# Expert tiles in one loop: widths of 256, 384 and 320 columns chosen by registers, and a separate home for the first tile's rows

## The chip, the cores and the metric

The kernel runs on one core of a Trainium2 chip, in one launch. The metric is the device time of the launch in microseconds. The kernel before was timed three times: 393.6, 394.78 and 395.65 us, median 394.78 us. All shares and rows below come from one profiled execution of it.

## The reference

The input is x of shape (2, 256, 32, 32), that is 2048 tokens of 256 channels. The block does, in float32:

```
x = x + conv_attention(ln_over_channels(x))
t = tokens(x)                         # 2048 x 256
xt = ln(t)
gate = softmax(xt @ Wg)               # 8 experts
topv, topi = top_k(gate, 2); topv /= sum(topv) + 1e-6
for e in range(8):
    h  = gelu(xt @ W1[e] + b1[e])     # 256 -> 1024
    ye = h @ W2[e] + b2[e]            # 1024 -> 256
    out += ye * scores[:, e]          # zero where e is not among the token's two
x = x + out
```

The inputs are drawn from a fixed seed. The reference's own top_k on them gives the experts 895, 673, 139, 692, 243, 574, 160 and 720 tokens (4096 in all).

## The kernel before, in words

The launch has two parts. The first, up to about 150 us, normalises, runs the attention, adds its output to x and computes the gates. It is the same in both kernels. The second is the expert layer, a loop over tiles of gathered tokens, and the change is there.

**Blocks and tiles.** An expert's tokens are sorted into blocks of 128; an expert has at least two. That gives 7, 6, 2, 6, 2, 5, 2 and 6 blocks, 36 in all. A tile holds two blocks, and where an expert's count is odd, its first tile holds three (TILE = 384 columns): 17 tiles, of which the first of expert 0 and the first of expert 5 are wide. The registers of every engine get the tile numbers from one word for each expert in `bounds`, which VectorE computes (L1153 to L1187). VectorE also makes from a matmul's table `row_in` and `row_out` (L1191, L1193), the rows that a tile gathers and adds to.

**A tile.** GpSimd gathers three blocks of rows from DRAM into `xg` (L531, always three, for the tile after the next). TensorE transposes them (`turn_x`, L1586), ScalarE copies the transposed x into `x_hi` and VectorE takes the rest `x - x_hi` as `x_lo`; every product is three matmuls, hi times hi, hi times lo and lo times hi (`product3`, L1287 to L1289). Layer 1 (`layer1`, L1608) computes eight pieces of 128 hidden channels over 256 or 384 columns. ScalarE applies gelu (L826, L829), VectorE splits h (L1233), and layer 2 (`layer2`, L1618) takes for each of the eight pieces three matmuls of 256 columns for each block. VectorE adds the bias (`y_sum`, L1252), and in the next tile's first piece scales by the gate (`y_scaled`, L1224); GpSimd adds the rows to the output in DRAM, one indirect DMA for each block (L579).

**What sets the order.** Every engine runs its own list of instructions and meets the others at semaphores. On TensorE four pieces of layer 1 run first, then pieces of layer 2 and layer 1 in turns, then the transposes of the next tile, then the last four pieces of layer 2. The code holds a tile of width 384 and a tile of width 256 for each of two sets of weight buffers, in a loop over pairs of experts. The other engines have the code of each expert written out. GpSimd, for a tile t, waits for the transposes of tile t+1, gathers tile t+2, waits for `y_scaled` of tile t, and issues its adds; `y_scaled` of the next tile waits until these adds have landed, since they read `y_out`. While an expert's first tile runs, ScalarE and VectorE also split the next expert's weights (L840, L1243), and the queue of SyncE loads an expert's weights (L410) once the gather of a certain tile has landed.

**The first tile.** It is gathered before anything is in `xg`. Each of its three blocks has a semaphore, and TensorE transposes each as it lands, the third into other banks:

```
for i in range(WIDE):
    pe.wait_ge(first_gathered[i], 16)
    ...
```

The third block's transposes, its `x_hi` (L851) and its `x_lo` (L1263) come before the first matmul of layer 1. The gather of the second tile waits until the first has been transposed, since both use `xg`.

## Time and profile before

| | |
|---|---|
| timed runs | 393.6, 394.78, 395.65 us, median 394.78 us |
| span of the profiled execution, first to last instruction | 391.8 us |
| TensorE matmul busy | 358.1 us, 91% of the span |
| VectorE / ScalarE / GpSimd busy | 257.1 / 253.7 / 180.8 us |
| chain that ended last | PE 74%, DVE 10%, ACT 5%, issue 4%, POOL 4%, DMA 1% |
| adds to the output (L579) | 36 |
| gathers (L531) | 57, that is 19 times three |

The page gives the span of the profiled execution and no other time of it; what the runs take beyond the span is 394.78 - 391.8 = 3.0 us at the median. PE is TensorE, DVE VectorE, ACT ScalarE, POOL GpSimd. A chain in which PE holds 74% says that in most of the launch the next matmul waited for nothing but the one before it. The busy shares of the other engines are averages over both parts of the launch.

### The profile page before, as it was taken

The page shows a single profiled execution, that of the slowest core. Times are in us where ns is not written, and L with a number is a line of the kernel's source. Part 1 is how long each engine was busy: PE and PEld are TensorE (multiplying, and loading weights), DVE is VectorE, ACT ScalarE, POOL GpSimd, SP SyncE. Part 2 cuts the span into 40 slices and gives each one's busy share as a digit, 9 for nine tenths or more (in the row PEclk, how much of TensorE's full clock was granted, in tenths as well). Part 3 has the DMA queues.
Part 4 walks back from the last instruction along what each step waited for, and adds up shares of the span by engine and source line. Part 5 has one row for each costly group of instructions (what it writes and reads, how often), then busy time and mean ns, then how long its engine had stood idle before and what let it go on. Part 6 is the DMA issues. An engine that isn't in the chain of part 4 may idle for free.

```text
span 391.8 us, 8350 instructions
## 1 busy us (share of the span) xinstructions
PE 358.1 (91%) x2500; PEld 324.4 (83%) x2501; DVE 257.1 (66%) x650; ACT 253.7 (65%) x555; POOL 180.8 (46%) x233
## 2 busy tenths in 40 slices
PE   5989978999999988799999999999999999999950
PEld 4435456888788977799999999999999999999950
DVE  5859378688676899466539556894467764944530
ACT  1496557668666777486559656887568865875520
POOL 5800000002005555505776765777566547756562
PEclk9999999999999968999999999999999999999995
DMA  7810000000003377523833483375733734333342
GB/s 266 281 47 2 0 1 2 0 2 0 0 3 109 119 297 252 195 90 94 234 67 46 107 229 56 59 238 118 224 66 57 228 68 69 55 56 61 51 63 32
DMA packets 22966, 38.63 MB, mean 99 GB/s; under 512 B 2576, under 2 KB 17296, under 8 KB 22800
## 3 DMA queue, kind: packets, MB, share of 16 engines
q1 hardware_dynamic: 14896, 25.41, 19.1%
q0 software_dynamic: 8032, 12.82, 18.4%
q14 instruction: 28, 0.23, 0.2%
q8 instruction: 10, 0.16, 0.2%
HBM read 28.85 MB, written 9.37 MB: 98 GB/s over the span
## 4 chain that ended last, share of the span: by engine, by line
PE 74%; DVE 10%; ACT 5%; issue 4%; POOL 4%; DMA 1%; POOLq 0%; DVEq 0%; ACTq 0%
PE banks L1287 12%; PE banks L1289 12%; PE banks L1288 12%; PE banks L1627 9%; PE banks L1631 9%; PE banks L1629 8%; PE banks L1402 3%; PE banks L1325 3%; PE banks L1586 2%; ACT prob L683 2%; POOL xg L531 1%; DVE expx L924 1%; ACT pt_hi L692 1%; PE banks L1472 1%; DVE hot_q L1087 1%
## 5 line engine op out<-in xcount | busy, mean ns | idle before, releaser
L826 ACT ACTIVATE h_raw<-banks,b1t 128x256 f32<-128x256 f32 (+1 forms) x136 | 68.1, 501 | 64.4 <-PE banks L1289 64.4
L1233 DVE TENSOR_TENSOR h_lo<-h_raw,h_hi 128x256 fp32r<-128x256 f32 (+1 forms) x136 | 58.7, 439 | 65.8 <-ACT h_hi L829 64.6
L1627 PE MATMUL banks<-w_hi,h_hi 128*128 128x256 f32 x288 | 83.0, 288 | 0.5 <-DVE h_lo L1233 0.5
L1631 PE MATMUL banks<-w_hi,h_lo 128*128 128x256 f32 x288 | 81.4, 283 | 0.0
L1629 PE MATMUL banks<-w_lo,h_hi 128*128 128x256 f32 x288 | 81.4, 283 | 0.0
L579 POOL DMA_INDIRECT out_rows<-y_out,idx_out x36 | 65.8, 1827 | 32.5 <-DVE y_out L1224 22.3
L1287 PE MATMUL banks<-x_hi,w_hi 128*128 128x256 f32 (+1 forms) x272 | 79.0, 290 | 0.5 <-DVE x_lo L1263 0.5
L1289 PE MATMUL banks<-x_hi,w_lo 128*128 128x256 f32 (+1 forms) x272 | 78.6, 289 | 0.0
L1288 PE MATMUL banks<-x_lo,w_hi 128*128 128x256 f32 (+1 forms) x272 | 78.6, 289 | 0.0
L531 POOL DMA_INDIRECT xg<-xn_rows,idx_in x57 | 59.3, 1041 | 27.8 <-POOL idx_in L525 16.3
L829 ACT ACTIVATE h_hi<-banks,b1t 128x256 fp32r<-128x256 f32 (+1 forms) x136 | 68.1, 501 | 0.0
L1627 PEld LDWEIGHTS banks<-w_hi,h_hi 128*128 128x128 f32 x288 | 55.1, 191 | 0.9 <-DVE h_lo L1233 0.9
L1629 PEld LDWEIGHTS banks<-w_lo,h_hi 128*128 128x128 f32 x288 | 55.1, 191 | 0.0
L1631 PEld LDWEIGHTS banks<-w_hi,h_lo 128*128 128x128 f32 x288 | 55.1, 191 | 0.0
L1287 PEld LDWEIGHTS banks<-x_hi,w_hi 128*128 128x128 f32 x272 | 52.1, 191 | 0.7 <-issue 0.6
L1288 PEld LDWEIGHTS banks<-x_lo,w_hi 128*128 128x128 f32 x272 | 52.1, 192 | 0.0
L1289 PEld LDWEIGHTS banks<-x_hi,w_lo 128*128 128x128 f32 x272 | 52.0, 191 | 0.0
L483 POOL TENSOR_SCALAR rstd<-x_square 128x4 f32<-128x4 f32 x4 | 1.0, 246 | 100.2 <-ACT xn L712 100.2
L1243 DVE TENSOR_TENSOR w_lo<-w_raw,w_hi 128x512 fp32r<-128x512 f32 x56 | 37.9, 687 | 0.9
L840 ACT ACTIVATE w_hi<-w_raw 128x512 fp32r<-128x512 f32 x56 | 36.5, 674 | 0.0
L692 ACT ACTIVATE pt_hi<-banks 128x512 fp32r<-128x512 f32 x32 | 17.4, 594 | 15.4 <-PE banks L1402 15.4
L954 DVE TENSOR_REDUCE rmax<-banks 128x1 f32<-128x1024 f32 x16 | 19.5, 1221 | 7.7 <-PE banks L1289 7.7
(220 smaller groups left out, 661.4 us busy)
## 6 DMA issues: line engine op xcount, KB each, us to landing
w_raw<-in_w SPq DMA_DIRECT2D x16, 1024.0 KB, 7.9
xn_rows<-xn SPq DMA_DIRECT2D x2, 1056.0 KB, 4.7
x<-in_x_tok SPq DMA_DIRECT2D x4, 512.0 KB, 6.2
out_rows<-x SPq DMA_DIRECT2D x1, 2048.0 KB, 9.3
b2b<-in_b SPq DMA_DIRECT2D x1, 1024.0 KB, 4.8
xg<-xn_rows,idx_in POOLq DMA_INDIRECT x57, 3.3
out_rows<-y_out,idx_out POOLq DMA_INDIRECT x36, 3.9
out_rows<-x POOLq DMA_DIRECT2D x1, 384.0 KB, 3.2
```

Source lines behind the costliest of these rows:

```text
L531: pool.indirect_dma_start(xg[:, i, :], None, xs_d, bass.IndirectOffsetOnAxis(ap=idx_in[:, i:i + 1], axis=0)).then_inc(done, 16)
L579: pool.indirect_dma_start(out_d, bass.IndirectOffsetOnAxis(ap=idx_out[:, i:i + 1], axis=0), y_out[:, i, :], None, compute_op=ALU.add).then ...
L826: act.activation(h_raw[j % RING][:, 0:w], banks[:, j % RING, 0:w], ACT.Gelu, bias=bias)
L829: act.activation(h_hi[:, j, 0:w], banks[:, j % RING, 0:w], ACT.Gelu, bias=bias).then_inc(gelu_done, 1)
L1233: dve.tensor_tensor(h_lo[:, j, 0:w], h_raw[j % RING][:, 0:w], h_hi[:, j, 0:w].bitcast(F32), ALU.subtract).then_inc(h_split, 1)
L1243: dve.tensor_tensor(w_lo[(e + 1) % 2][:, c], w_raw[(e + 1) % 2][:, c], w_hi[(e + 1) % 2][:, c].bitcast(F32), ALU.subtract).then_inc(w_spli ...
L1287: pe.matmul(out, a_hi, b_hi, start=start, stop=False)
L1288: pe.matmul(out, a_hi, b_lo, start=False, stop=False)
L1289: return pe.matmul(out, a_lo, b_hi, start=False, stop=stop)
L1627: pe.matmul(out, h_hi[:, j, r], w_hi[e % 2][:, c], start=j == 0 and i < 2, stop=False, skip_group_check=width == WIDE)
L1629: pe.matmul(out, h_hi[:, j, r], w_lo[e % 2][:, c], start=False, stop=False, skip_group_check=width == WIDE)
L1631: ins = pe.matmul(out, h_lo[:, j, r], w_hi[e % 2][:, c], start=False, stop=j == HJ - 1, skip_group_check=width == WIDE)
```

## The change

An expert with n blocks now gets ceil(n/3) tiles, of three blocks, and as many narrow tiles of two as are needed to come out at n; the narrow ones come first. For the counts above this is 14 tiles: expert 0 has 2, 2 and 3 blocks; 1 has 3, 3; 2 has 2; 3 has 3, 3; 4 has 2; 5 has 2, 3; 6 has 2; 7 has 3, 3. In an expert's last tile, if it is wide and the last block holds at most 64 tokens, layer 1 takes only 320 columns. The tokens in the last blocks number 127, 33, 11, 52, 115, 62, 32 and 80, so this holds for experts 1, 3 and 5.

TensorE's code has one tile instead of two for each set of weight buffers. Each piece of layer 1 chooses among three sets of six matmuls by comparing the tile's number with two registers, and each piece of layer 2 steps over the third block's matmuls by another comparison. The other engines still have a variant of a tile for each width, now four for each expert. ScalarE and VectorE work on 384 columns in a 320 column tile too. The first tile's rows go to `xg_first`, a part of `xn2`, so the gather of the second tile follows at once. The word in `bounds` is finished after `row_in` instead of before it.

```diff
+        xg_first = xn2[:, 0:WIDE, :]
...
-            word = eng.value_load(bounds[0:1, 0, bass.ds(e, 1)], min_val=8, max_val=264 * TMAX + 7)
-            why = "VectorE counts at most TMAX tiles"
-            first = nc.s_assert_within(word // 256, 0, TMAX - 1, skip_runtime_bounds_check_because=why)
-            after = nc.s_assert_within(word % 256 // 8, 1, TMAX, skip_runtime_bounds_check_because=why)
-            return first, after, word % 8 // 4, word % 2, word % 4 // 2
+            word = eng.value_load(bounds[0:1, bass.ds(e, 1)], min_val=1, max_val=WORD_MAX)
+            why = "VectorE counts at most TMAX tiles, and at most two narrow ones in an expert"
+            first = nc.s_assert_within(word // 1024, 0, TMAX - 1, skip_runtime_bounds_check_because=why)
+            after = nc.s_assert_within(word % 1024 // 32 + word % 2, 1, TMAX, skip_runtime_bounds_check_because=why)
+            narrow = nc.s_assert_within(word % 32 // 8, 0, 2, skip_runtime_bounds_check_because=why)
+            return first, after, narrow
...
+            def first_gather():
+
+                pool.tensor_copy(idx_first[:, :], row_in[:, 0, :]).then_inc(idx_in_set, 1)
+                pool.wait_ge(idx_in_set, 1)
+                pool.sem_inc(gathers_begun, 1)
+                for i in range(WIDE):
+                    pool.indirect_dma_start(xg_first[:, i, :], None, xs_d,
+                                            bass.IndirectOffsetOnAxis(ap=idx_first[:, i:i + 1], axis=0)
+                                            ).then_inc(first_gathered[i], 16)
...
-            gather(0)
-            pool.wait_ge(bounds_ready, 2)
-            t0, odd0 = 0, 0
-
-            for i in range(WIDE):
-                pool.wait_ge(first_gathered[i], 16)
-            keep_scores(0)
+            first_gather()
+            gather(1)
+            pool.wait_ge(bounds_ready, 1)
+            t0 = 0
+
+            first_scores()
             move_scores(0)
-            pool.wait_ge(xg_turned, 1)
-            gather(1)
...
-                pool.wait_ge(y_added, block * 16 + 16)
+                pool.wait_ge(y_added, pool.snap(added, min_val=16, max_val=48 * TMAX))
+                pool.sem_inc(adds_landed, 1)
...
+            def first_x_high(narrow):
+
+                with act.If(narrow):
+                    act.wait_ge(xg_turned, 1)
+                    act.activation(x_hi[:, :, 0:2 * P], banks[:, 6:8, 0:2 * P], ACT.Copy).then_inc(xhi_done, 1)
+                with act.Else():
+                    act.wait_ge(first_turned, 1)
+                    act.activation(x_hi[:, :, 0:2 * P], banks[:, 6:8, 0:2 * P], ACT.Copy).then_inc(first_high, 1)
+                    act.wait_ge(xg_turned, 1)
+                    act.activation(x_hi[:, :, 2 * P:], banks[:, 4:6, 0:P], ACT.Copy).then_inc(xhi_done, 1)
...
+                _, t1, narrow = experts[e]
+                with act.If(narrow):
+                    tile(t0, e, 2, True)
+                with act.Else():
                     tile(t0, e, WIDE, True)
-                with act.Else():
-                    tile(t0, e, 2, True)
-                with act.If(more):
-                    with act.Fori(t0 + 1, t1) as t:
-                        tile(t, e, 2, False)
+                with act.If(narrow // 2):
+                    tile(second(t0), e, 2, False)
+                rest = act.snap(t0 + 1 + narrow // 2, max_val=TMAX)
+                with act.If(rest < t1):
+                    with act.Fori(rest, t1) as t:
+                        tile(t, e, WIDE, False)
...
+            meanwhile(dve.tensor_scalar(parts_i[:, 0, :], parts_i[:, 2, :], 43.0, 86.0, ALU.mult, ALU.add), 5)
+            meanwhile(dve.tensor_scalar(parts_i[:, 0, :], parts_i[:, 0, :], 7, None, ALU.logical_shift_right), 6)
+
+            dve.tensor_copy(parts[:, 0, 1:E + 1], parts_i[:, 0, :]).then_inc(dve_step, 1)
+            steps[0] += 1
+            meanwhile(dve.scalar_tensor_tensor(parts[:, 1, 1:E + 1], parts_i[:, 0, :], float(WIDE), parts_i[:, 2, :],
+                                               ALU.mult, ALU.subtract), 7)
...
+            then(dve.tensor_scalar(col_q[:, :], k_f[:, 1:2], col_m[:, :], col_a[:, :], ALU.min, ALU.add))
+            dve.tensor_scalar(place[:, :], iota_r[:, 0:SLOTS], k_f[:, 0:1], col_q[:, :], ALU.subtract, ALU.is_equal
+                              ).then_inc(place_ready, 1)
...
+            dve.tensor_scalar(half_i[:, :], blocks_i[0:1, 0, :], P // 2, None, ALU.bitwise_and).then_inc(dve_step, 1)
...
+            dve.tensor_scalar(trims[:, :], half_i[:, :], 0.0, -31.0, ALU.is_equal, ALU.mult).then_inc(dve_step, 1)
...
             dve.tensor_scalar(row_in[:, :, :], table, -1.0, 0.0, ALU.add, ALU.max).then_inc(slots_ready, 1)
...
+            dve.scalar_tensor_tensor(bounds[:, 0:E], word[:, :], 8.0, steer[:, :], ALU.mult, ALU.add
+                                     ).then_inc(bounds_ready, 1)
...
-            def turn_x(n, turned_whole):
+            def turn_x(n, wide_from, wide_below):
 
                 pe.wait_ge(x_gathered, n * (16 * WIDE))
-                with pe.If(turned_whole == n):
-                    turn_block(2)
+                with pe.If(wide_from <= n):
+                    with pe.If(n < wide_below):
+                        turn_block(2)
                 turn_block(0)
...
+            def first_turn(wide_from):
+
+                first_block(0)
+                with pe.If(wide_from <= 0):
+                    first_block(1).then_inc(first_turned, 1)
+                    keep_busy(2, 0)
+                    first_block(2).then_inc(xg_turned, 1)
+                with pe.Else():
+                    first_block(1).then_inc(xg_turned, 1)
+
+            def layer1(t, e, j, wide_from, short_from):
...
+                def columns(w):
...
+                        c = slice(k * H + j * P, k * H + (j + 1) * P)
+                        ins = product3(banks[:, j % RING, 0:w], w_hi[e % 2][:, c], w_lo[e % 2][:, c],
+                                       x_hi[:, k, 0:w], x_lo[:, k, 0:w], k == 0, k == KC - 1)
+                    ins.then_inc(l1_ready)
...
+                with pe.If(t < wide_from):
+                    columns(2 * P)
+                with pe.Else():
+                    with pe.If(t < short_from):
+                        columns(WIDE * P)
+                    with pe.Else():
+                        columns(WIDE * P - P // 2)
...
+                rows(0)
+                with pe.If(wide_from <= t):
+                    rows(2)
+                rows(1).then_inc(l2_done, 1)
...
+                first, short, narrow = word // 1024, word % 1024 // 32, word % 32 // 8
+                pe.reg_mov(first_tile[n], first)
+                pe.reg_mov(first_wide[n], first + narrow)
+                pe.reg_mov(first_short[n], short)
+                pe.reg_mov(end_tile[n], short + word % 2)
+                pe.reg_mov(wide_end[n], short + word % 2 + word % 4 // 2)
...
-                    with pe.If_ne(is_odd[n], 0):
-                        tile(pe.snap(first_tile[n], min_val=0, max_val=TMAX - 1), e, n, WIDE)
-                    with pe.If_lt(first_narrow[n], end_narrow[n]):
-                        with pe.Fori(first_narrow[n], end_narrow[n]) as t:
-                            tile(t, e, n, 2)
+                    with pe.Fori(first_tile[n], end_tile[n]) as t:
+                        tile(t, e, n)
```

On TensorE, a narrow tile's first piece of layer 1 before; L1655 and L1610 are register operations ahead of two waits:

```order
L1655 ISA
L1610 ISA
L1287 MATMUL banks<-x_hi,w_hi 128x256
L1288 MATMUL banks<-x_lo,w_hi 128x256
L1289 MATMUL banks<-x_hi,w_lo 128x256
L1287 MATMUL banks<-x_hi,w_hi 128x256
L1288 MATMUL banks<-x_lo,w_hi 128x256
L1289 MATMUL banks<-x_hi,w_lo 128x256
L1610 REGISTER_ALU
```

And the fifth piece of a tile now; L1675 compares with the first wide tile, L1678 with the first of 320 columns (whose six matmuls follow the rows shown):

```order
L1675 COMPARE_AND_BRANCH
L1337 MATMUL banks<-x_hi,w_hi 128x256
L1338 MATMUL banks<-x_lo,w_hi 128x256
L1339 MATMUL banks<-x_hi,w_lo 128x256
L1337 MATMUL banks<-x_hi,w_hi 128x256
L1338 MATMUL banks<-x_lo,w_hi 128x256
L1339 MATMUL banks<-x_hi,w_lo 128x256
L1675 UNCONDITIONAL_BRANCH
L1678 COMPARE_AND_BRANCH
L1337 MATMUL banks<-x_hi,w_hi 128x384
L1338 MATMUL banks<-x_lo,w_hi 128x384
L1339 MATMUL banks<-x_hi,w_lo 128x384
```

Six matmuls in a row have become six behind a comparison, a branch behind them, and for wide tiles a second comparison; of the three sets one is executed.

On VectorE, the end of the routing before, from the last column of the table's place to `row_in`:

```order
L1178 TENSOR_SCALAR place<-iota_r,col_q 128x81
L1181 TENSOR_SCALAR many<-parts 1x8
L1182 SCALAR_TENSOR_TENSOR flags<-parts,many 1x8
L1183 SCALAR_TENSOR_TENSOR flags<-parts,flags 1x8
L1184 SCALAR_TENSOR_TENSOR flags<-before,flags 1x8
L1185 SCALAR_TENSOR_TENSOR bounds<-before,flags 1x8
L1187 CAST bounds<-before 1x8
L1191 TENSOR_SCALAR row_in<-banks 128x81
L1192 SCALAR_TENSOR_TENSOR empty<-banks,spare_row 128x81
L1193 SCALAR_TENSOR_TENSOR row_out<-banks,empty 128x81
```

And now, from behind `place`:

```order
L1208 TENSOR_TENSOR wides<-parts 1x8
L1210 TENSOR_SCALAR half_i<-blocks_i 1x8
L1211 SCALAR_TENSOR_TENSOR wide_next<-parts 1x8
L1213 SCALAR_TENSOR_TENSOR word<-before 1x8
L1217 TENSOR_SCALAR trims<-half_i 1x8
L1218 SCALAR_TENSOR_TENSOR word<-word,parts 1x8
L1222 TENSOR_TENSOR trims<-trims,wides 1x8
L1227 TENSOR_SCALAR row_in<-banks 128x81
L1229 SCALAR_TENSOR_TENSOR steer<-wide_next,trims 1x8
L1232 SCALAR_TENSOR_TENSOR empty<-banks,spare_row 128x81
L1233 SCALAR_TENSOR_TENSOR bounds<-word,steer 1x8
L1235 SCALAR_TENSOR_TENSOR row_out<-banks,empty 128x81
```

Between `place` and `row_in` seven operations on eight numbers stand instead of six; most no longer need the one before them, and the word (`bounds`) has moved behind `row_in`. Ahead of `place` there is one operation fewer (L1175 has no successor).

On GpSimd, the first gathers before, up to the first expert's word:

```order
L525 COPY idx_in<-row_in 128x3
L531 DMA xg<-xn_rows,idx_in 128x264 x3
L540 COPY score_next<-xg 128x24
L545 COPY score<-score_next 128x24
L525 COPY idx_in<-row_in 128x3
L531 DMA xg<-xn_rows,idx_in 128x264 x3
L340 TENSOR_LOAD bounds
```

And now:

```order
L549 COPY idx_first<-row_in 128x3
L553 DMA xn<-xn_rows,idx_first 128x264 x3
L538 COPY idx_in<-row_in 128x3
L543 DMA xg<-xn_rows,idx_in 128x264 x3
L562 COPY score_next<-xn 128x24
L573 COPY score<-score_next 128x24
L344 TENSOR_LOAD bounds
```

The second tile's copy of indices and its three gathers have moved ahead of the two copies of scores.

## Rows read from the trace of the kernel before

**Rows 1.** Windows of five tiles: us, busy PE, PEld, DVE, ACT, POOL, PEclk, DMA, GB/s
```profile
162.18:179.66 17.48, 17.48 (x124) 17.44 (x125) 10.55 (x17) 12.76 (x25) 6.07 (x8) 1.00 0.42 151
...
179.66:191.62 11.96, 11.96 (x102) 11.96 (x101) 6.05 (x15) 7.08 (x17) 6.93 (x9) 1.00 0.76 218
...
275.65:288.40 12.75, 12.22 (x103) 12.01 (x101) 5.66 (x14) 7.08 (x17) 7.69 (x11) 1.00 0.61 154
288.40:300.56 12.16, 12.16 (x104) 12.16 (x103) 10.13 (x21) 10.79 (x25) 7.42 (x10) 1.00 0.33 56
300.56:317.94 17.38, 17.38 (x126) 17.34 (x125) 12.33 (x24) 12.76 (x25) 9.64 (x11) 1.00 0.58 168
```
**Rows 2.** Chain of waits, the last tile's transposes: start us, us, what
```profile
374.64 0.46 PE banks L1586 x4
```
**Rows 3.** Waits from 160 us on: waiting, releaser, us in total, times, longest
```profile
DVE y_out L1224 <- DMA out_rows<-y_out,idx_out: 1.8, 3, 1.4
```
**Rows 4.** Timeline of PE, first tile: start us, us, engine line, operation, idle before, releaser
```profile
158.80 0.44 PE L1602 MATMUL banks<-ident,xg 128*128 128x128 f32 x2 [0.71 <-DMA xg<-xn_rows,idx_in]
...
160.62 0.44 PE L1602 MATMUL banks<-ident,xg 128*128 128x128 f32 x2 [0.93 <-DMA xg<-xn_rows,idx_in]
```
**Rows 5.** Timeline of ACT and of DVE, first tile
```profile
159.28 0.60 ACT L849 ACTIVATE x_hi<-banks 128x512 fp32r<-128x512 f32 x1 [4.10 <-PE banks L1602]
...
159.91 0.69 DVE L1260 TENSOR_TENSOR x_lo<-banks,x_hi 128x512 fp32r<-128x512 f32 x1 [1.36 <-ACT x_hi L849]
```
**Rows 6.** Chain of waits, just ahead of the first matmul of layer 1
```profile
161.94 0.24 issue
```
**Rows 7.** Timeline of DVE and PE at the end of the routing
```profile
150.68 0.27 DVE L1175 TENSOR_SCALAR col_z<-col_z,k_one,k_move 128x1 f32<-128x1 f32 x1
...
151.29 0.26 DVE L1178 TENSOR_SCALAR place<-iota_r,col_q 128x81 f32<-128x81 f32 x1
...
152.38 0.22 DVE L1191 TENSOR_SCALAR row_in<-banks 128x81 uint32<-128x81 f32 x1
...
151.70 0.42 PE L1580 MATMUL banks<-place,slot_t 128*128 128x81 f32 x2 [0.68 <-DVE place L1178]
```
**Rows 8.** PE's sequencer (PEldq) and transposes by line: count, ns min/median/max, first and last start
```profile
L1592 PEldq COMPARE_BRANCH  x17: 81/210/257, 172.4 to 372.5; - x17
...
L1586 PE MATMUL banks<-ident,xg x70: 270/272/276, 174.9 to 374.8; 128*128 128x128 f32 x70
...
L1682 PEldq COMPARE_BRANCH  x4: 73/223/223, 238.1 to 376.4; - x4
...
L1655 PEldq FUSED_REGOPS  x17: 51/65/65, 162.0 to 365.3; - x17
...
L1658 PEldq ALU_OP  x17: 32/32/32, 163.4 to 366.6; - x17
```
**Rows 9.** Instruction packets on queue q8: whole span, then 0 to 219 us (packets, MB, share)
```profile
q8 instruction: 10, 0.16, 0.2%
...
q8 instruction: 10, 0.16, 0.3%
```
**Rows 10.** POOL's gathers and adds by line, and the adds' time to landing
```profile
L531 POOL DMA_INDIRECT xg<-xn_rows,idx_in x57: 942/987/1557, 153.8 to 379.0; - x57
...
L579 POOL DMA_INDIRECT out_rows<-y_out,idx_out x36: 1558/1630/4080, 183.8 to 382.9; - x36
...
DMA to landing us min/median/max: 3.6/3.9/9.4
```
**Rows 11.** Timeline of DVE and POOL at the end
```profile
377.99 0.76 DVE L1252 TENSOR_TENSOR y_sum<-banks,b2b 128x256 f32<-128x256 f32 x2 [0.79 <-PE banks L1631]
379.18 0.88 DVE L1224 TENSOR_SCALAR y_out<-y_sum,score 128x256 f32<-128x256 f32 x3 [0.43 <-DVE y_sum L1252]
...
381.00 1.63 POOL L579 DMA_INDIRECT out_rows<-y_out,idx_out  x1 [0.87 <-POOL idx_out L573]
382.94 1.59 POOL L579 DMA_INDIRECT out_rows<-y_out,idx_out  x1 [0.31 <-issue]
```

248 lines of the change are left out of this document (121 added, 127 removed).

## The prediction, on record before the changed kernel ran

> **What bounds the kernel now.** I read the chain of waits first: TensorE holds most of it, so a change of its work in the expert layer counts in full, and what other engines save there counts for nothing. Then I cut the expert layer into windows at each tile's first matmul [rows 1]. A narrow tile takes 11.96 us, a wide one 17.38 (17.48 for the first, whose first matmul starts cold), and TensorE is busy in all of it. The tile ahead of the wide one of expert 5 takes 12.16, since it transposes a third block: 0.20. The layer runs from 162.18 [rows 1] to 377.99, where the last tile's bias add starts [rows 11], that is 215.8 us. Fifteen narrow tiles, two wide ones and one third block make 15 x 11.96 + 2 x 17.38 + 0.20 = 214.4, so 1.4 are stalls; the largest is in the window of 12.75 us, 0.8 above a clean tile. The waits say whose: the scaling of y waited for adds to the output that had not landed, at most 1.4 us [rows 3].
>
> What lies outside the layer is the start, in which the reader should see a chain gather, transposes, x_hi, x_lo, matmul [rows 4 to 6], and the end, 391.8 - 377.99 = 13.8 us of adds and landings. The sum is made on this execution's span of 391.8; the median of the timed runs lies 3.0 above it, and I add that.
>
> **The tiles.** A matmul of 256 columns costs (11.96 - 0.46) / 96 = 0.120 us, with 0.46 for the four transposes [rows 1, 2]. A wide tile has 48 matmuls of layer 1 and 72 of layer 2: (17.38 - 0.46 - 72 x 0.120) / 48 = 0.173 for 384 columns. So three narrow tiles (35.9) and two wide ones (34.8, and 0.4 for third blocks) hold the same six blocks in nearly the same time: fewer tiles alone bring little. The 320 columns bring more. No row shows that shape; it lies between its neighbours, 0.120 and 0.173, and halfway is nearest to a time that goes with the columns. Each trimmed tile then saves 48 x 0.0265 = 1.27 us; the ends are 0 and 2.54. New sum: 6 x 11.96 + 8 x 17.38 - 3 x 1.27 + 8 x 0.20 = 208.6, against 214.4: **5.8 us less** (2.0 to 9.6).
>
> **The start.** Expert 0 now begins with a narrow tile. The third block's gather, transposes at 160.62 [rows 4] and what follows go off the path. Late next is the second block: its transposes at 158.80, x_hi at 159.28 for 0.60, x_lo at 159.91 for 0.69, and 0.24 to the matmul [rows 4 to 6] give 160.84 for 162.18, 1.3 less. VectorE's reading of the first word and the branches on it, which now stand ahead of x_lo, lie beside x_hi; without that cover they would cost a few tenths. The gather also starts sooner. The operations up to `place` are one fewer: one of the two steps between 150.68 and 151.29, 0.30. From `place` to `row_in` six steps that wait for each other or follow in a row take 1.09, 0.18 each [rows 7]; now four operations stand side by side, then two, then one, which I estimate at five such steps, 0.9. The table's matmul ends at 152.12 today, is 0.3 earlier too, and then ends just ahead of `row_in`. I take 0.45 (0 to 0.55). Start: **1.8 less** (1.3 to 1.9). The second tile's three gathers, moved ahead of the copies of scores, delay those by three gathers of about 1 us [rows 10]; they are wanted only by the scaling of the first tile's y, a whole tile later.
>
> **The branches.** Each pair of pieces in a narrow tile now has about three branches on TensorE's sequencer, in a wide one five. Today's branch at L1592 takes 81 to 257 ns, 210 at the median, starts at 172.4, and the transposes behind it start at 174.9; the last of them are at 372.5 and 374.8 [rows 8]. So the sequencer runs more than 2 us ahead of the matmuls and its branches cost nothing now. Whether it stays ahead: it issued the first 24 matmuls from 162.0 to 163.4 [rows 8], at most 0.058 each. A narrow pair is then at most 12 x 0.058 + 3 x 0.21 = 1.33 against 1.44 of matmuls, a full wide pair 15 x 0.058 + 5 x 0.21 = 1.92 against 2.12, a short one 1.92 against 1.96. All fit. With 257 ns for each branch the excess over 48, 40 and 24 pairs would be 1.4, 1.4 and 4.7, together 7.5 us: that is the upper end, 0 the lower, since added branches take no matmul away. I take 0.5, for tile starts, where a wait for x_lo uses up most of the lead. The registers kept for the next expert are computed behind the same lead.
>
> **Waits for the adds.** The 36 adds stay 36, but now come by threes after eight of the tiles, and narrow tiles of 12 us stand behind three of these (experts 2, 4 and 6). An add takes 1.63 on GpSimd, 4.08 at worst, and 3.9 to land, 9.4 at worst; a gather takes 0.99 [rows 10]. GpSimd is busy 6.9 to 7.7 of a narrow tile [rows 1]; one add more still fits. The loads of weights meet such adds today and will again. I leave the 1.4 us of stalls and add 0.2; the ends are all gone, and the second rival below.
>
> **The end.** The last tile has three blocks instead of two: one more bias add (0.76 / 2 = 0.38) and one more output add behind the other, 382.94 - 381.00 = 1.94 [rows 11]. Nothing lies behind which they could hide. The gathers that precede these adds end near the same time as y's scaling now; the last layer 2 pieces grow by 12 matmuls, 1.4 us, so the gathers drop off the path. **2.3 more** (1.9 to 2.7).
>
> Sum: 391.8 - 5.8 - 1.8 + 0.5 + 0.2 + 2.3 = 387.2; with 3.0, **390.2 us**.
>
> **Rivals.**
> 1. The trimming doesn't take effect, or a trimmed matmul takes as long as a full one. For it: no row shows 320 columns, and whether a tile is trimmed hangs on one bit of a count. Against: matmul times grow with columns in every shape shown. It takes 3.8 away: 394.0.
> 2. Adds by threes turn into a wait: a narrow tile behind a three block tile is too short for its adds. For it: the stall of 0.8 has this cause already, with two adds. If at each of the three places one more add (1.94) and a late landing (9.4 - 3.9 = 5.5) came on the path in full, that would be 22 us: 412. Against: today's adds as a rule land in time, and TensorE can still run its first pieces while y waits. From 2.2 us at each place on, 396.8, the kernel is slower than before by what can be told.
> 3. TensorE's code is fetched again and again, as it now skips pieces of it all through a tile. Against: today it also skips a wide tile's code and jumps back over the whole pair of experts at L1682 in 73 to 223 ns [rows 8], and queue q8, on which 16 KB packets of code come, has its ten packets all before 219 us and none after [rows 9], while the loop runs on; the loop is about as long as before (222 matmuls for each weight buffer against 228). Ten packets take 0.3% of 16 engines over 219 us, 1.05 us each. If each of 14 tiles exposed one, the time would be 390.2 + 14.7 = 404.9; from 0.5 us a tile on the change is slower. The Trainium skill, "Runtime: NRT & Kernel Launch", section on instruction fetch mechanics, has the rule for this: a taken branch whose target lies outside the two pages held makes the engine wait for a fetch. By that rule these jumps would stall; the rows show jumps across the loop that don't, so I give it little.
>
> **How the numbers follow.** A difference under 0.5% (2 us) can't be told from no change here. The forecast 0.64; its own range is 388.0 (no stalls left) to 392.7. Rival 1 0.07, and other cases that leave little, such as half of rival 2 or branches near their upper end, 0.14: 393 to 396.7. Rival 2 in full 0.09, rival 3 0.04, further mishaps of that size 0.02: above 396.8. Range 387.8 to 396.5. Faster 0.64, the same 0.07 + 0.14 = 0.21, slower 0.09 + 0.04 + 0.02 = 0.15.
>
> **What would show it.** In the profile after: 14 tiles; narrow ones near 12.0 us, wide near 17.4 to 17.6, the second tiles of experts 1, 3 and 5 near 16.1; matmuls of 128x320 in the list by form, 3 x 48 of them; the first matmul of layer 1 near 160.4 with no third block ahead; three adds at the end and the last bias add about 14 to 16 us ahead of the span's end. Rival 1 would show no 320 columns or no shorter tile; rival 2 idle of TensorE behind h_lo in experts 3, 5 and 7, with the scaling of y waiting for a DMA; rival 3 idle of TensorE that only its own issue ends, and packets on q8 after 219 us. The forecast is wrong if the tiles are longer than computed by over 0.3 us each without such a wait.

## The result, and the profile after

The changed kernel takes 391.76 us (median of 10 runs, 390.02 to 395.59) beside 394.42 us for the kernel before (10 runs, 393.06 to 397.1): ratio 0.994, 95% interval 0.9912 to 0.9969. 390.2 us was forecast, with a range of 387.8 to 396.5 and faster as the likeliest. In these runs the direction and the time came out. Six further executions, the first experiment below, gave 394.18 us and a ratio of 0.9965 (0.9919 to 1.001), which cannot be told from no change. Of the terms behind the time, two were mis-sized, two errors inside the start cancelled, and one piece at the end of the program was not foreseen.

The profiled execution of the changed kernel took 395.59 us, with a span of 393.8: it is the longest of its ten. In its first 150 us the granted clock of TensorE was 0.91 of full speed, where a later profile of the same kernel has 0.98, that is, TensorE ran longer at 1.2 instead of 2.4 GHz, and the first matmul of layer 1 stands at 164.23 and not at the 160.33 of that profile. The part behind that matmul can be read from it as it is.

Tiles of the changed kernel, cut at their first matmuls; the columns are those of [rows 1]. From the top: expert 0's two narrow tiles, its wide one, expert 1's trimmed tile, the narrow tiles of experts 2 and 5, and expert 7's last one. The last row is the whole layer:

```profile
164.23:177.15 12.92, 12.69 (x100) 12.13 (x101) 9.70 (x18) 10.80 (x25) 5.07 (x8) 1.00 0.67 207
177.15:189.40 12.25, 12.25 (x103) 12.25 (x103) 5.72 (x15) 7.08 (x17) 6.45 (x10) 1.00 0.74 214
189.40:206.98 17.58, 17.58 (x128) 17.55 (x127) 6.88 (x14) 9.08 (x17) 8.33 (x11) 1.00 0.25 47
224.57:240.68 16.11, 16.11 (x127) 16.10 (x125) 7.28 (x15) 8.78 (x17) 8.69 (x11) 1.00 0.65 181
240.68:253.01 12.33, 12.32 (x104) 12.12 (x103) 10.60 (x23) 10.80 (x25) 8.44 (x7) 1.00 0.30 46
298.87:311.94 13.07, 12.77 (x104) 12.33 (x103) 10.73 (x24) 10.90 (x25) 8.97 (x12) 1.00 0.50 137
...
164.23:375.96 211.73, 211.13 (x1608) 208.97 (x1608) 125.33 (x254) 140.28 (x294) 120.80 (x133) 1.00 0.46 109
```

The reader should see that the wide tile (17.58, with a third block of the next tile turned in it) and the trimmed one (16.11) are what was computed, and that narrow tiles are 0.1 to 1.0 us above their 11.96, or 12.16 with a third block turned. TensorE is busy in all of a wide tile; in expert 0's first and expert 5's narrow tile it is idle for 0.2 to 0.3 us, and its weight loads for 0.7 to 0.8. The list of groups by form has the trimmed shape, 48 of each of three lines (busy us, mean ns; ends are modelled):

```profile
L1337 PE MATMUL banks<-x_hi,w_hi 128*128 128x320 f32 x48 | 15.0, 312 | 0.0
L1339 PE MATMUL banks<-x_hi,w_lo 128*128 128x320 f32 x48 | 14.8, 309 | 0.0
L1338 PE MATMUL banks<-x_lo,w_hi 128*128 128x320 f32 x48 | 14.8, 309 | 0.0
```

The end, where the timeline of the changed kernel answers to [rows 11], followed by the last instruction of GpSimd's program, in the list of what stands on the line that closes the engines' programs (ns min/median/max, start), after and, in the second fence, before:

```profile
375.96 1.09 DVE L1294 TENSOR_TENSOR y_sum<-banks,b2b 128x256 f32<-128x256 f32 x3 [2.01 <-PE banks L1697]
377.08 0.88 DVE L1266 TENSOR_SCALAR y_out<-y_sum,score 128x256 f32<-128x256 f32 x3
378.88 1.65 POOL L608 DMA_INDIRECT out_rows<-y_out,idx_out  x1 [2.21 <-DVE y_out L1266]
380.83 1.61 POOL L608 DMA_INDIRECT out_rows<-y_out,idx_out  x1 [0.30 <-issue]
382.75 1.56 POOL L608 DMA_INDIRECT out_rows<-y_out,idx_out  x1 [0.30 <-issue]
...
L56 POOLq DRAIN  x1: 6855/6855/6855, 386.8 to 386.8; - x1
```
```profile
L56 POOLq DRAIN  x1: 4300/4300/4300, 387.3 to 387.3; - x1
```

From the start of the last bias add to the end it is 393.8 - 375.96 = 17.8 us, where it was 13.8 [rows 11]. Of these 4.0 us, 2.56 are the closing DRAIN.

### The profile page after: what moved, and what is told of

It is laid out like the page before. It is cut to its first block, busy times and chain, and to the rows that moved or that the text cites. A ratio compares the mean times of both kernels' runs of the same rounds, so it can differ in the third digit from the quotient of the medians.

```text
span 393.8 us, 8094 instructions
## 1 busy us (share of the span) xinstructions
PE 358.5 (91%) x2352; PEld 322.7 (82%) x2353; DVE 248.2 (63%) x612; ACT 243.4 (62%) x503; POOL 168.8 (43%) x212
## 4 chain that ended last, share of the span: by engine, by line
PE 77%; DVE 8%; ACT 6%; issue 4%; POOL 2%; DVEq 0%; ACTq 0%; POOLq 0%
PE banks L1337 11%; PE banks L1339 11%; PE banks L1338 11%; PE banks L1693 8%; PE banks L1695 8%; PE banks L1697 8%; PE banks L1375 5%; PE banks L1452 4%; PE banks L1566 2%; PE banks L1636 2%; PE banks L1370 2%; ACT prob L713 2%; POOL out_rows L608 1%; PE banks L1522 1%; PE banks L1358 1%
## 5 line engine op out<-in xcount | busy, mean ns | idle before, releaser
L856 ACT ACTIVATE h_raw<-banks,b1t 128x384 f32<-128x384 f32 (+1 forms) x112 | 61.8, 552 | 69.6 <-PE banks L1339 69.6
L1275 DVE TENSOR_TENSOR h_lo<-h_raw,h_hi 128x384 fp32r<-128x384 f32 (+1 forms) x112 | 55.8, 501 | 66.2 <-ACT h_hi L859 65.3
L1337 PE MATMUL banks<-x_hi,w_hi 128*128 128x256 f32 (+2 forms) x224 | 69.5, 310 | 1.2 <-DVE x_lo L1305 1.1
L1339 PE MATMUL banks<-x_hi,w_lo 128*128 128x256 f32 (+2 forms) x224 | 68.8, 307 | 0.0
L1338 PE MATMUL banks<-x_lo,w_hi 128*128 128x256 f32 (+2 forms) x224 | 68.8, 307 | 0.0
L859 ACT ACTIVATE h_hi<-banks,b1t 128x384 fp32r<-128x384 f32 (+1 forms) x112 | 61.8, 551 | 0.0
L543 POOL DMA_INDIRECT xg<-xn_rows,idx_in x45 | 45.4, 1010 | 21.8 <-POOL idx_in L538 12.6
L1337 PEld LDWEIGHTS banks<-x_hi,w_hi 128*128 128x128 f32 x224 | 42.6, 190 | 2.1 <-issue 2.1
L1338 PEld LDWEIGHTS banks<-x_lo,w_hi 128*128 128x128 f32 x224 | 42.6, 190 | 0.0
L1339 PEld LDWEIGHTS banks<-x_hi,w_lo 128*128 128x128 f32 x224 | 42.4, 189 | 0.0
```

What stands on the lines that cost most here:

```text
L543: pool.indirect_dma_start(xg[:, i, :], None, xs_d, bass.IndirectOffsetOnAxis(ap=idx_in[:, i:i + 1], axis=0)).then_inc(x_gathered, 16)
L856: act.activation(h_raw[j % RING][:, 0:w], banks[:, j % RING, 0:w], ACT.Gelu, bias=bias)
L859: act.activation(h_hi[:, j, 0:w], banks[:, j % RING, 0:w], ACT.Gelu, bias=bias).then_inc(gelu_done, 1)
L1275: dve.tensor_tensor(h_lo[:, j, 0:w], h_raw[j % RING][:, 0:w], h_hi[:, j, 0:w].bitcast(F32), ALU.subtract).then_inc(h_split, 1)
L1337: pe.matmul(out, a_hi, b_hi, start=start, stop=False)
L1338: pe.matmul(out, a_hi, b_lo, start=False, stop=False)
```

## The experiments

The theory: the layer is TensorE's time, matmuls go with their columns, and branches cost nothing while the sequencer needs less time for a pair of pieces than the matmuls do. The rivals were those of the prediction. Times scatter by 4 to 6 us between executions of one kernel, so stages are compared beside the medians. A ratio is always to the kernel before, timed on the same chip; the experiments ran on several chips.

**The same kernel again.**

> The changed kernel, unchanged, to have its profile at an ordinary clock in the first part and its ratio to before on one chip. Theory (tiles and start give about 6 us, the end takes 2 back): 0.988 to 0.994 of before; expert layer 211 to 212 us from the first matmul of layer 1 to the first bias add of the last tile; first tile 12.5 to 13 us, as its code is fetched for the first time. Rival (the first profile's slow start belongs to the change): the first matmul of layer 1 again near 164 us.

Measured: 394.18 us (391.1 to 395.77, 6 runs), ratio 0.9965 (0.9919 to 1.001). The first matmul of layer 1 is at 160.33, where 160.4 was forecast. But two of the six executions are near 391.5 and four lie between 393.5 and 395.8. This profile is of the longest, 395.77, and its expert layer took 215.8 us, not the 211 to 212 expected; the first tile took 13.26, also more than expected. The largest part is one tile: the narrow tile of expert 5, which follows expert 4's only tile, also narrow, took 17.07 us where it had taken 13.07. Windows of these two tiles, the waits in the second, and GpSimd's and VectorE's timelines there:

```profile
283.25:295.34 12.09, 12.09 (x102) 11.92 (x101) 10.34 (x22) 10.81 (x25) 8.25 (x7) 1.00 0.33 47
295.34:312.41 17.07, 14.39 (x103) 13.79 (x103) 11.07 (x24) 11.04 (x25) 12.95 (x12) 0.90 0.40 100
...
PE banks L1636 <- DMA xg<-xn_rows,idx_in: 2.6, 1, 2.6
...
298.40 0.99 POOL L543 DMA_INDIRECT xg<-xn_rows,idx_in  x1 [0.30 <-issue]
299.70 5.08 POOL L543 DMA_INDIRECT xg<-xn_rows,idx_in  x1 [0.30 <-issue]
...
303.54 0.42 DVE L1275 TENSOR_TENSOR h_lo<-h_raw,h_hi 128x256 fp32r<-128x256 f32 x1
304.00 0.69 DVE L1285 TENSOR_TENSOR w_lo<-w_raw,w_hi 128x512 fp32r<-128x512 f32 x1
304.74 0.42 DVE L1275 TENSOR_TENSOR h_lo<-h_raw,h_hi 128x256 fp32r<-128x256 f32 x1
```

TensorE waited 2.6 us at the transposes for a gather, and that gather was late because GpSimd took 5.08 us to issue it, against about 1 for the one ahead of it. Through that time VectorE ran h_lo and w_lo without a gap: pairs of them start 0.94 us apart, until w_lo at 304.00 comes 0.13 late and h_lo at 304.74 likewise; at 299.70 + 5.08 = 304.78 the gather is issued. Rival 2's sign names expert 5, but its condition, a narrow tile behind a three block tile, is not met here, since expert 4's tile is narrow, and its mechanism is not the one seen: no add was late to land; the issue of a gather was stretched. An unbroken run of VectorE is not enough for it. In the profile of the changed kernel VectorE ran the same instructions as closely, from 302.92 on, and the same gather took 1.22 us:

```profile
303.20 1.22 POOL L543 DMA_INDIRECT xg<-xn_rows,idx_in  x1 [0.30 <-issue]
```

**The trimming taken out.**

```
-            dve.tensor_scalar(trims[:, :], half_i[:, :], 0.0, -31.0, ALU.is_equal, ALU.mult)
+            dve.tensor_scalar(trims[:, :], half_i[:, :], 0.0, 0.0, ALU.is_equal, ALU.mult)
```

> The trimming is switched off (its factor -31 becomes 0); all wide tiles take 384 columns. Theory (matmul time goes with columns): the second tiles of experts 1, 3 and 5 take 17.4 us instead of 16.1, and the launch 3.8 us more than the changed kernel, near 0.999 of before. Rival (other engines set the pace of a wide tile): no more than 1 us.

Measured: 395.01 to 396.45 us in four runs, median 395.3, and 403.3 and 403.4 in two others, which the ratio leaves out: 1.0009 (0.9967 to 1.0051). The second tile of expert 1, 16.11 us above, is the row below, and those of experts 3 and 5 took the same:

```profile
220.45:237.83 17.38, 17.38 (x126) 17.34 (x125) 7.20 (x15) 9.07 (x17) 8.91 (x11) 1.00 0.63 168
```

17.38 - 16.11 = 1.27 a tile, 3.8 in all: the term of the sum to its last digit. Rival 1 is out, and without the trimming hardly anything would be left of the gain: the ratio is that of no change.

**Two more branches in each piece.** Two comparisons that are always true stand ahead of each piece's columns and rows on TensorE's sequencer.

```
+                with pe.If(t < wide_below):
+                    with pe.If(t < wide_below):
                         with pe.If(t < wide_from):
                             columns(2 * P)
```

> Each piece of layer 1 and of layer 2 gets two more comparisons on TensorE that are always true. Theory (the sequencer hides its branches as long as a pair's instructions take less than its matmuls: now about 1.2 of 1.44 us in a narrow pair and 1.5 to 1.7 of 2.1 in a wide one): four more comparisons of 0.13 us a pair put the narrow pair at about 1.7, so each narrow tile takes 1 to 2 us longer, 6 to 12 us in all, and wide tiles 0 to 1 us. Rival (branches are hidden altogether): within 1 us of the changed kernel. Rival (each branch costs its time): 14 x 16 x 2 x 0.13 = 58 us.

Measured: 401.94 us, ratio 1.02 (1.0154 to 1.0246). Windows of expert 4's narrow tile, expert 5's narrow tile and a wide one:

```profile
291.27:304.98 13.71, 12.69 (x102) 12.06 (x101) 11.53 (x25) 10.79 (x25) 8.88 (x8) 1.00 0.35 50
304.98:319.86 14.88, 13.19 (x102) 12.46 (x102) 11.11 (x24) 10.90 (x25) 11.10 (x12) 1.00 0.66 194
209.93:227.51 17.58, 17.58 (x128) 17.55 (x127) 12.08 (x23) 12.76 (x25) 9.37 (x11) 1.00 0.30 48
```

The wide tile has not moved by 0.01 us; expert 4's narrow tile grew from 12.09 to 13.71, some 0.2 for each of its eight pairs of pieces. So the branches of the change itself are hidden, with a margin that two more use up in narrow tiles only.

**Narrow tiles at 192 columns.** Layer 1 of the narrow tiles computes 192 of their 256 columns.

```
-                    columns(2 * P)
+                    columns(P + P // 2)
```

> Layer 1 of every narrow tile takes 192 columns instead of 256, which leaves out the last 64 columns of x in narrow tiles (their results are not the reference's). Measures what a shape below 256 columns costs. Theory (time goes with columns all the way down): a matmul goes from 0.120 to 0.093 us, a narrow tile from 12.0 to 10.7 us where nothing else holds it, 6 x 1.27 = 7.6 us in all. Rival 1 (the sequencer holds a narrow tile at 1.2 us a pair, 10.1 us and its fixed parts): about the same 10.5 to 11.5, 3 to 7 us. Rival 2 (a shape under 256 columns runs at a lower rate): narrow tiles get longer.

Measured: 394.72 us, ratio 0.9987 (0.9949 to 1.0026). Expert 4's tile took 12.01 where it had taken 12.09:

```profile
281.76:293.77 12.01, 11.72 (x102) 11.52 (x101) 10.34 (x22) 10.79 (x25) 8.23 (x7) 1.00 0.34 48
```

A quarter of layer 1's columns taken away from a narrow tile brought 0.08 us there, and at most 0.42, in expert 0's second tile, where 1.3 was expected. Both rivals have a share. Layer 1's matmuls in expert 4's tile start 0.109 us apart on the mean, where they were 0.120 and the theory had 0.093; so their time did not fall with the columns, and 0.5 us was to be had. Most of that was lost again at the change to the next tile, where TensorE waits for its own issue; the two matmuls below start 0.57 us apart, and 0.25 in the changed kernel.

```profile
293.20 0.28 PE L1697 MATMUL banks<-w_hi,h_lo 128*128 128x256 f32 x1
293.77 0.35 PE L1337 MATMUL banks<-x_hi,w_hi 128*128 128x192 f32 x1 [0.30 <-issue]
```

So a narrow tile has little to give on either count, and trimming pays in wide tiles. Expert 5's tile took 16.38 here, with a gather issued in 4.54 us.

**A gap behind each low part of the weights,** in the kernel after and in the kernel before. The first tells whether VectorE's unbroken run stretches GpSimd's issues.

```
                                               w_hi[(e + 1) % 2][:, c].bitcast(F32), ALU.subtract).then_inc(w_split, 1)
+                            dve.wait_ge(w_split, HJ * (e + 1) + piece + 1)
```

> The kernel after the change, but VectorE waits after each low part of the next expert's weights (a subtraction that reads two SBUF tiles) until that instruction has ended, so that a short gap opens behind it; no work is left out. Theory: in the narrow tiles VectorE runs such subtractions back to back, and while it does GpSimd cannot finish issuing an indirect DMA; the gap lets it through. Then the first add of the narrow tiles that is issued in 3.13 to 3.15 us at about 241, 287 and 332 us falls to 1.6 to 2.3 us, no gather is issued in 4.5 to 5.1 us, the tile that took 17.07 us in one profile takes 12.1 to 13.1 in every one, and the median comes to 390.5 to 392 us, ratio 0.990 to 0.994, without executions at 394 and 395 us. Rival: the long issues come from the ring of the DMA queue or from fetched code; then they stay at 3.1 and, in some executions, 4.5 to 5.1 us, and the times scatter from 391 to 396 us as before.

> The kernel before the change with the same short wait of VectorE after each low part of the next expert's weights; no work is left out. Theory: the long issues there (3.14 us at 207 us, 4.08 us at 256 us) fall to 1.6 to 2.3 us, and as an add stands behind them and no gather that TensorE waits for, the time falls by 0 to 0.8 us, ratio 0.998 to 1.0; the wait costs nothing since VectorE has idle time in each tile. Rival: each wait lengthens VectorE's chain and so the tiles; eight pieces of 0.1 us in seven experts, up to 5 us more.

Measured, after with gaps: 394.04 us (392.94 to 395.43, 12 runs), ratio 0.9986 (0.9959 to 1.0012). Before with gaps: 398.86 us, ratio 1.012 (1.0068 to 1.0171). GpSimd's gathers and adds by line (ns min/median/max), first the kernel after as seen again, then with the gaps, then the kernel before with the gaps, whose 4080 of [rows 10] answers to the last row:

```profile
L543 POOL DMA_INDIRECT xg<-xn_rows,idx_in x45: 945/981/5084, 159.2 to 375.7; - x45
L608 POOL DMA_INDIRECT out_rows<-y_out,idx_out x36: 1554/1622/3146, 177.6 to 382.9; - x36
```
```profile
L543 POOL DMA_INDIRECT xg<-xn_rows,idx_in x45: 944/979/1470, 158.0 to 373.9; - x45
L608 POOL DMA_INDIRECT out_rows<-y_out,idx_out x36: 1553/1628/2098, 177.2 to 381.1; - x36
```
```profile
L579 POOL DMA_INDIRECT out_rows<-y_out,idx_out x36: 1558/1624/1834, 185.8 to 388.3; - x36
```

The medians stand, the long ones are gone in both kernels: 5.08 and 3.15 us to 1.47 and 2.10, 4.08 to 1.83. For the adds this shows the mechanism: one of 3.14 to 3.15 us is in all nine profiles of the changed kernel and its variants without gaps, and in none with eight gaps. For the gather it is a strong hint and no more: it is long in two of those nine (5.08 and 4.54) and at most 1.57 in the other seven, so that one profile without a long one proves little. The Trainium skill, "GPSIMD Engine Reference", section on specifications, says that GpSimd shares its way into SBUF with VectorE and contends with VectorE instructions that take two inputs from SBUF; h_lo and w_lo are such instructions, and these rows agree; what decides when a gather is held up for the whole run is not shown.

The price was wrong. The wait costs 0.3 us a piece (h_lo to h_lo 1.23 to 1.29 apart, not 0.94), VectorE comes late for layer 2, and expert 5's tile waits for h_lo instead:

```profile
295.38:309.92 14.54, 12.92 (x104) 12.31 (x103) 11.13 (x24) 11.12 (x25) 9.07 (x11) 1.00 0.65 187
...
PE banks L1694 <- DVE h_lo L1275: 1.5, 2, 1.1
```

In the kernel before, where fifteen of the seventeen tiles are narrow, the rival's bill came in nearly whole: about 4 us.

**One gap, not eight.** VectorE waits only behind the third of the eight low parts.

```
+                            if piece == 2:
+                                dve.wait_ge(w_split, HJ * (e + 1) + piece + 1)
```

> The kernel after the change, but VectorE waits for the end of its own instruction after one of the eight low parts of the next expert's weights (the third), and not after all eight; no work is left out. Theory: the gap lets GpSimd finish the third gather of the narrow tile behind a narrow tile, so that no gather is issued in more than 2 us, the tile that took 13.1 or 17.1 us takes 12.9 to 13.4 us in every execution, and one gap of 0.3 us is made good within the tile: median 390.5 to 392 us, no execution above 393.5 us except where the first 150 us are longer. Rival: even one gap makes VectorE late for layer 2, as eight did: a narrow tile grows by 0.3 us or more in each of six experts, and the median stays at 393 to 394.5 us.

Measured: 392.57 us (390.63 to 398.11, 12 runs), ratio 0.9943 (0.9914 to 0.9972): that of the changed kernel, not better. Its profile is of an execution of 397.44 us, one of the two longest; in it the longest gather took 2.87 us and expert 5's tile 14.24, more than the 13.4 expected, and adds still took 3.15. The profile of the shorter program with the same gap, below, has 1.46 and 13.06. What one gap does to the stall is not settled by these.

**The last tile with two adds.**

```
-                        tile(t, e, WIDE)
+                        tile(t, e, 2 if e == E - 1 else WIDE)
```

> The kernel after the change, but the last tile issues two adds and not three: the rows of its third block are left out of the output. Theory: the instruction that ends GpSimd's program (DRAIN) takes 4.30 us before the change and 6.86 us after it because the last tile has two adds before and three after, some 2.2 us for each; then it is 4.2 to 4.6 us here, and with 1.9 us less for issuing the third add the end of the span comes 4.0 to 4.6 us sooner after TensorE's last matmul; 387 to 390 us, ratio 0.981 to 0.988. Rival: it hangs on GpSimd's new program (its length, the new semaphore, the register that counts the adds); then it stays at 6.8 to 6.9 us and only the 1.9 us of the third add's issue go.

Measured: 389.49 us (388.95 to 393.51, 4 runs), ratio 0.9889 (0.983 to 0.9947). The time fell by 2.3 us against the changed kernel. In the profiles it is 1.9, that of one add's issue: from the last tile's first bias add to the end it takes 15.96 us, where it took 17.88. The DRAIN did not change:

```profile
L56 POOLq DRAIN  x1: 6855/6855/6855, 381.1 to 381.1; - x1
```

**GpSimd's program shortened,** alone and with the one gap. One loop over an expert's narrow tiles and one over its wide ones stand for three copies and a loop.

```
-                with pool.If(narrow):
-                    tile(t0, e, 2)
-                with pool.Else():
-                    tile(t0, e, WIDE)
-                with pool.If(narrow // 2):
-                    tile(second(t0), e, 2)
-                rest = pool.snap(t0 + 1 + narrow // 2, max_val=TMAX)
+                rest = pool.snap(t0 + narrow, min_val=0, max_val=TMAX)
+                with pool.If(narrow):
+                    with pool.Fori(t0, rest) as t:
+                        tile(kept(t), e, 2)
```

> The kernel after the change, with GpSimd's program shortened: one loop over an expert's narrow tiles and one over its wide ones, where three copies of a tile's instructions and a loop stood for each expert (383 rows of GpSimd's program; 582 after the change, 482 before it); no work is left out. Theory: the instruction that ends GpSimd's program (DRAIN) takes 4.30 us before and 6.86 us after because that program is longer; by the line through these two it is 1.8 us here, in any case 4.3 us or less, the span from TensorE's last matmul to the end falls by 2.5 to 5 us, and the ratio comes to 0.980 to 0.990. Rival: it hangs on something else that the change brought (the unread semaphore, the counting register, what was issued last); then it stays at 6.8 to 6.9 us and the time within 0.5% of the kernel after the change.

> Both edits, the shorter program of GpSimd and the one gap of VectorE; no work is left out. If both theories hold it takes 386 to 389.5 us, ratio 0.978 to 0.988, and is the fastest of all; if the length of GpSimd's program is not what sets its last instruction, it lies with the kernel that has the gap alone.

Measured: 395.44 us (391.49 to 397.39, 12 runs), ratio 1.0033 (1.0015 to 1.0052); with the gap 393.8 us (393.21 to 395.39), ratio 0.9965 (0.9936 to 0.9995). The DRAIN is again the one below, so its length does not come from the program's:

```profile
L56 POOLq DRAIN  x1: 6855/6855/6855, 382.4 to 382.4; - x1
```

Why the shorter program is slower than the changed kernel by some 3 us is not settled: its one profile caught the fastest of its twelve executions (span 389.8), with expert 5's tile at 13.05. That the gap takes 1.6 us off it, and the upper half of its scatter, speaks for the stretched gather; no row of a slow execution shows it.

**The first tile made to wait for three rows' gathers.**

```
                 with pe.Else():
+                    pe.wait_ge(first_gathered[2], 16)
                     first_block(1).then_inc(xg_turned, 1)
```

> The kernel after the change, but the first tile, though it has two blocks, waits for the third gather of rows before its second block is turned, as the kernel before did; no work is left out. Theory: the start won 1.6 us because the first tile's matmuls no longer wait for the third gather and its turn; then 0.9 to 1.5 us of it are given back, from the first rows' indices to the first matmul of layer 1 it takes 9.2 to 9.8 us instead of 8.2 to 8.4, and the median rises by 0.9 to 1.5 us. Rival: the start is set by the copies and the split, or by the weights' low parts, and the gather issues no longer matter; then the stretch stays within 0.3 us of 8.3.

Measured: 394.4 us (10 runs), ratio 0.9987 (0.9948 to 1.0025). Timelines of TensorE, first with the wait, then without it (the kernel after, seen again):

```profile
162.22 0.44 PE L1652 MATMUL banks<-ident,xn 128*128 128x128 f32 x2 [3.08 <-DMA xn<-xn_rows,idx_first]
...
164.52 0.57 PE L1337 MATMUL banks<-x_hi,w_hi 128*128 128x256 f32 x1 [1.20 <-DVE x_lo L1305]
```
```profile
158.03 0.44 PE L1652 MATMUL banks<-ident,xn 128*128 128x128 f32 x2 [0.17 <-DMA xn<-xn_rows,idx_first]
...
160.33 0.38 PE L1337 MATMUL banks<-x_hi,w_hi 128*128 128x256 f32 x1 [1.19 <-DVE x_lo L1305]
```

The second block's turn waits 2.9 us longer for the DMA, and all of it reaches the first matmul: x_hi and x_lo of both blocks stand behind that turn. I had expected 0.9 to 1.5, because in the kernel before the first two blocks' copies lay beside the third gather. The direction of the start term is shown by these rows, and that it hangs on that gather; the ratios, 0.9987 here and 0.994 or 0.9965 for the changed kernel, agree but overlap.

**The second tile's gathers issued late again.** The call of the second tile's gathers goes back behind the first tile's scores.

```
             first_gather()
-            gather(1)
...
             move_scores(0)
+            gather(1)
```

> The kernel after the change, but the second tile's gathers are issued behind the first tile's scores again, as before the change, so that three gathers and not six are under way at the start; no work is left out. For the time, theory: the second tile's rows are wanted only at the end of the first tile, some 20 us after the first indices, so the early issue won nothing and TensorE's 14 tiles keep their times within 0.3 us. For GpSimd's last instruction (DRAIN, 4.30 us in every profile before, 6.86 us in every profile after, whatever its last adds and the length of its program): theory, it grows with the gathers that were under way at once, three more of them by 0.85 us each; then it is 4.2 to 4.4 us here and the ratio to the kernel before 0.984 to 0.991. Rival: it hangs on something else; then it stays at 6.86 us, and the time is that of the kernel after the change, 391 to 395 us.

Measured: 393.86 us (12 runs), ratio 0.9969 (0.9933 to 1.0004). The first two tiles, and the largest wait of the first one:

```profile
159.70:174.90 15.20, 12.87 (x101) 12.13 (x101) 9.72 (x17) 10.90 (x25) 6.01 (x10) 1.00 0.52 176
174.90:187.15 12.25, 12.25 (x104) 12.25 (x103) 5.73 (x14) 7.08 (x17) 6.49 (x10) 1.00 0.74 215
...
PE banks L1636 <- DMA xg<-xn_rows,idx_in: 2.1, 1, 2.1
```

The theory for the time fell: TensorE waits 2.1 us for the second tile's rows at the turn inside the first tile. With a first tile of 17.48 us [rows 1] late gathers did no harm; with one of 12 they would have cost 2 of the change's 2.7 us. The home of their own for the first tile's rows is what lets them start early. The DRAIN was 6855 ns once more.

## Why the prediction came out as it did

**The tiles and the branches.** Forecast 5.8 less, with 0.5 for branches and 0.2 for adds 5.1 less; measured 215.8 to 211.73, 4.1 less. Wide and trimmed tiles at their best were right to 0.02 us (17.58 and 16.11); expert 5's trimmed tile took 16.40 and two wide ones 17.68 and 17.70. Above the clean tiles of the sum the layer took 3.1 us more, for which the sum had 2.1 in stalls, branches and adds. Of the 3.1, the narrow tiles have 2.4, above all the first (12.92) and expert 5's (13.07). The waits of the changed kernel, first in the one, then in the other tile:

```profile
PEld banks L1693 <- issue: 0.4, 1, 0.4
PE banks L1693 <- issue: 0.2, 1, 0.2
...
PEld banks L1693 <- DVE h_lo L1275: 0.7, 2, 0.4
```

In expert 5's tile the weights waited for h_lo. In the first tile these waits are for TensorE's own sequencer, and they do not lie at the tile's start, which the branch term of 0.5 was put there for, but near its end:

```profile
174.83 0.19 PEld L1697 LDWEIGHTS banks<-w_hi,h_lo 128*128 128x128 f32 x1
175.41 0.19 PEld L1693 LDWEIGHTS banks<-w_hi,h_hi 128*128 128x128 f32 x1 [0.39 <-issue]
```

Between these two weight loads the sequencer computes registers for the next expert (L1717 and L1719, from 174.95 to 175.36). The step that failed here is "The registers kept for the next expert are computed behind the same lead", a term put at nothing: in the first tile no lead was left by then, and this place alone cost 0.35 us. In expert 4's tile the same operations run beside the matmuls and cost nothing. Why the first tile has no lead there is not shown. The sequencer's margin in a pair of pieces was read rightly, as two more branches show.

**The start.** Forecast 1.8 less, 160.4; measured 160.33 in the profile without the slow first part. That it came out to 0.1 is partly luck. In that profile `row_in` came 0.39 us sooner, near the 0.45 forecast, but the second block's turn came 0.77 sooner, as the first gather was issued faster than before:

```profile
153.41 1.14 POOL L553 DMA_INDIRECT xn<-xn_rows,idx_first  x1 [0.94 <-POOL idx_first L549]
```
```profile
153.79 1.56 POOL L531 DMA_INDIRECT xg<-xn_rows,idx_in  x1 [0.94 <-POOL idx_in L525]
```

And from the end of x_lo to the first matmul it took 0.51 us, not the 0.24 of the sum. The two differences, 0.32 and 0.27, cancel. One cover was left out as well: the early gathers of the second tile are themselves on the path, with 2.1 us, once the first tile is narrow.

**Waits for the adds.** The step that failed is "I leave the 1.4 us of stalls and add 0.2". It priced the adds by their landing, and that wait did not grow: y's scaling waited for adds once, 1.2 us, in the changed kernel's profile, and 1.8 us in three times before [rows 3]. What it left out is how long GpSimd needs to issue a gather beside VectorE: 5.08 and 4.54 us in two profiles, which made expert 5's tile 4.0 and 3.3 us longer. How often this strikes is not shown, with one profile for each kernel; the longest of the changed kernel's first ten executions, 395.59, was long for another reason, the clock ahead of the layer. Nothing of rival 2's 22 us was seen.

**The end.** Forecast 2.3 more; measured 4.0. The third add's 1.94 was right, as its removal shows. The 0.38 for one more bias add was not seen: from the first bias add to the first output add it is 2.92 us, and was 3.01, when the last gathers stood ahead of the adds (now, as forecast, they do not). From the start of the last add to the end it is 11.05 us, and was 8.86. So without the DRAIN's growth the end would have come to some 1.5 more. That the DRAIN on GpSimd would grow by 2.56 us was not thought of, since no row of before shows why it has a length at all.

**Around the span.** 3.0 us were added as the distance of one profiled execution's span from the median of other runs. What lies around a span is 1.8 us (395.59 against 393.8): the profiled execution of before was simply a short one. With the measured terms the sum is 391.8 - 4.1 - 1.85 + 4.0 = 389.85, and with 1.8 it is 391.65, against 391.76 measured. So the time forecast was too low by 1.7 for the end and 1.0 for the tiles, and too high by 1.2 here: part of its nearness is errors that cancel, and part is which executions were timed, as the second median of 394.18 is 4.0 above the forecast. Rival 3 did not occur: all ten packets of code on q8 again come before 219 us.

**What stays open.** What makes the DRAIN 4.30 us in both profiles of kernels with the old code (before, and before with gaps) and 6.86 in all those with the new: not the last tile's adds, not the length of GpSimd's program, not the gathers under way at the start. Taking out the new semaphore that carries the wait for the adds was not tried, nor was the register that counts them. Open too are how often a gather's issue is stretched, and what besides VectorE's unbroken run it takes.

## What to carry to other kernels

Before a loop's pieces are made shorter, compare what the sequencer needs for a piece with what the matmuls of the shortest piece take; where the two are close, cut columns in the long tiles and not in the short ones. A shorter tile also moves every prefetch that the longer one hid: look at what is wanted inside it, as the second tile's gathers here. And take the frame around a span from one and the same execution, never from a median of others.

## What the hardware showed that was not expected

- GpSimd's issue of an indirect DMA, 0.94 to 1.5 us as a rule for a gather, took 4.5 to 5.1 us in two of nine profiles beside VectorE instructions with two SBUF inputs back to back. An add's, 3.14 to 3.15 us at the longest in all nine, fell to 2.10 with a gap behind each w_lo, and from 4.08 to 1.83 in the kernel before.
- A wait of VectorE for its own last instruction costs about 0.3 us each time.
- Layer 1 at 192 columns instead of 256 shortens a narrow tile from 12.09 to 12.01 us only; its matmuls start 0.109 us apart instead of 0.120.
- The DRAIN that closes GpSimd's program takes 4.30 or 6.86 us, the same in every profile of the kernels with the new code and within 1 ns in those with the old, and no data of the kernel moves beside it.
